# Loading x in seven chunks, with the first norm's mean and subtraction run chunk by chunk

### What is the reference?

```python
def _layernorm(x, axis=-1, eps=1e-05):
    m = jnp.mean(x, axis=axis, keepdims=True)
    v = jnp.var(x, axis=axis, keepdims=True)
    return (x - m) / jnp.sqrt(v + eps)
```

### Which lines change?

X is loaded in seven chunks, two transfers each (one for each half of the tokens), with one semaphore a chunk; the setup block no longer waits for them. In the first norm VectorE waits for a chunk, reduces it to its mean, scales it and subtracts it, before the next chunk; the loop is unrolled. The other norms keep the old form. Seven semaphores more are cleared in the last stage.

```diff
+            if arrived:
+                for i in range(NCH):
+                    g = bass.ts(i, G2)
+                    dve.wait_ge(arrived[i], 32)
+                    ch.done(nc.vector.tensor_reduce(mean[:, g], env.X[:, g, :], AX.X, ALU.add))
+                    ch.done(nc.vector.tensor_scalar(mean[:, g], mean[:, g], 1.0 / C, None, ALU.mult))
+                    nc.vector.tensor_tensor(xc[:, g, :], env.X[:, g, :], bc(mean[:, g], [P, G2, C]), ALU.subtract).then_inc(s["centered"], 1)
+            else:
...
-    norm_stage(env, "na_norm", 1e-6, env.xT)
+    norm_stage(env, "na_norm", 1e-6, env.xT, arrived=env.arrived)
...
-            for a in range(2):
-                sp.dma_start(Xv[:, a], x[a]).then_inc(s["loaded"], 16)
-            sp.wait_ge(s["loaded"], ONE + 32)
+            for i in range(NCH):
+                for a in range(2):
+                    sp.dma_start(Xv[:, a, i * CG:(i + 1) * CG], x[a][:, i * CG:(i + 1) * CG]).then_inc(env.arrived[i], 16)
...
-            for sem in [env.seated, env.blanked, env.spared] + env.put:
+            for sem in [env.seated, env.blanked, env.spared] + env.put + env.arrived:
```

More of the change, by code:

```diff
@@ L150, in keep_busy, with norm_stage @@
         nc.tensor.matmul(ps, env.ident[:, :], env.X[:, 0:8, :].rearrange("p t c -> p (t c)"), start=True, stop=True)
-def norm_stage(env, name, eps, xT, renorm=False, std2_all=None, steps=None):
+def norm_stage(env, name, eps, xT, renorm=False, std2_all=None, steps=None, arrived=None):
     nc = env.nc
@@ L183, in _ @@
             ch = Count(dve, s["chain"])
[L184 to L188, removed]
+            if arrived:
[6 more added lines that the diff above has]
+            else:
+                ch.done(nc.vector.tensor_reduce(mean[:, :], env.X[:, :, :], AX.X, ALU.add))
+                ch.done(nc.vector.tensor_scalar(mean[:, :], mean[:, :], 1.0 / C, None, ALU.mult))
+                with dve.Fori(0, NCH) as i:
+                    g = bass.ts(i, G2)
+                    nc.vector.tensor_tensor(xc[:, g, :], env.X[:, g, :], bc(mean[:, g], [P, G2, C]), ALU.subtract).then_inc(s["centered"], 1)
             ch.total, ch.base, ch.n = ch.n, ch.n, 0
@@ L2969, in setup_stage @@
     with Stage(env, "setup") as st:
-        s = st.sems("loaded cleared made")
+        s = st.sems("cleared made")
         block = st.open_block()
@@ L3021, in program @@
         env.spared = ctx.enter_context(nc.semaphore("spared"))
+        env.arrived = [ctx.enter_context(nc.semaphore(f"arrived{i}")) for i in range(NCH)]
         env.put = [ctx.enter_context(nc.semaphore(f"put{b}")) for b in range(2)]
```

### What did one profiled run look like?

One profiled execution on the slowest core, in us unless ns is written; L12 is line 12 of the kernel. 1 busy time (PEld: TensorE's weight loads), 2 busy tenths in 40 slices (PEclk: granted clock), 3 DMA queues, 4 the chain that ended last, 5 costly groups with the idle time before them and its releaser, 6 DMA issues. The chain is left out here.

```text
span 3934.2 us, 52460 instructions
## 1 busy us (share of the span) xinstructions
PE 2851.4 (72%) x17099; PEld 1469.9 (37%) x17100; DVE 2337.9 (59%) x2782; ACT 1322.8 (34%) x1835; POOL 575.0 (15%) x767
## 2 busy tenths in 40 slices
PE   4399999999947654001999993788857486598997
PEld 3145445454536523000333331566632344222222
DVE  4799888888644645300666665677763705355554
ACT  2211111111024321000555552455633201477775
POOL 0000000000000003875455552100000100000000
PEclk8699999999979975555999996899978797799998
DMA  4600000000020019201000002000000000100001
GB/s 75 138 3 5 2 5 2 5 5 3 5 38 0 0 37 62 69 26 41 25 28 27 28 28 75 12 0 0 0 9 0 14 0 0 28 0 0 0 0 33
DMA packets 157655, 81.63 MB, mean 21 GB/s; under 512 B 126242, under 2 KB 147284, under 8 KB 156436
## 3 DMA queue, kind: packets, MB, share of 16 engines
q1 hardware_dynamic: 144148, 66.79, 9.1%
q0 software_dynamic: 13440, 13.99, 1.1%
HBM read 45.90 MB, written 34.84 MB: 21 GB/s over the span
## 5 line engine op out<-in xcount | busy, mean ns | idle before, releaser
L919 PE MATMUL na_psO<-xT,ident 128*128 128x448 f32 x1470 | 606.6, 569 | 59.4 <-DVE xT L726 59.3
L1934 DVE SCALAR_TENSOR_TENSOR gated_hid<-gated_psL,gated_undo,gated_sl 128x512 f32<-128x512 f32 x280 | 209.9, 749 | 411.6 <-ACT gated_sl L1892 405.9
L919 PEld LDWEIGHTS na_psO<-xT,ident 128*128 128x128 f32 x1470 | 291.3, 200 | 352.5 <-issue 264.7
L2961 DVE TENSOR_TENSOR gelu_hid<-gelu_gate,gelu_act 128x896 f32<-128x896 f32 x224 | 244.1, 1092 | 223.8 <-PE gelu_psY L2871 121.4
L722 DVE TENSOR_TENSOR xT<-na_sc,na_v 128x2800 f32<-128x2800 f32 x105 | 322.5, 3071 | 39.3 <-PE na_psO L919 35.1
L2929 ACT ACTIVATE gelu_act<-gelu_psU,gelu_b,gelu_undo 128x896 f32<-128x896 f32 x224 | 245.2, 1098 | 104.5 <-PE gelu_psU L2888 104.4
L1892 ACT ACTIVATE gated_sl<-gated_psU,gated_undo 128x512 f32<-128x512 f32 x280 | 192.4, 687 | 237.9 <-PE gated_psL L1816 237.9
L1766 POOL DMA_INDIRECT gated_y_rows<-gated_yr,gated_to x224 | 216.4, 966 | 214.6 <-DVE gated_yr L1924 161.6
L844 ACT ACTIVATE na_sc<-na_psS 128x392 f32<-128x392 f32 x105 | 52.1, 498 | 575.8 <-PE na_psS L907 575.8
L1816 PE MATMUL gated_psU<-gated_xs,gated_w 128*128 128x512 f16 x672 | 203.4, 385 | 34.1 <-DVE gated_hid L1934 33.4
L1564 POOL DMA_INDIRECT gated_sorted_x<-gated_in_rows,gated_in_seat x196 | 209.7, 1070 | 112.6 <-issue 112.6
(11 more groups left out here) (523 smaller groups left out, 4818.1 us busy)
## 6 DMA issues: line engine op xcount, KB each, us to landing
gated_sorted_x<-gated_in_blank SPq DMA_DIRECT2D x1, 7392.0 KB, 23.6
gated_xr<-gated_sorted_x SPq DMA_DIRECT2D x56, 132.0 KB, 2.1
gated_out_y<-gated_y_rows SPq DMA_DIRECT2D x14, 448.0 KB, 6.1
gated_y_rows<-gated_yr,gated_to POOLq DMA_INDIRECT x224, 2.1
na_rows_o<-na_turned SPq DMA_DIRECT2D x60, 56.0 KB
na_rows_v<-na_qkv_rows SPq DMA_DIRECT2D x14, 224.0 KB, 3.1
xT<-na_rows_v SPq DMA_DIRECT2D x8, 392.0 KB, 16.8
gated_sorted_x<-gated_in_rows,gated_in_seat POOLq DMA_INDIRECT x196, 2.2
```

Source lines behind the costliest of these rows:

```text
L919: last = nc.tensor.matmul(psO[parity][:, 0:HD * W], env.ident[:, :], ring[b][:, l].rearrange("p c j -> p (c j)"), start=(kr == 0 and l == ...
L1934: nc.vector.scalar_tensor_tensor(hid[k][j][:, :], psL[j % 2][:, :], undo3[:, :], sl[j % 2][:, :], ALU.mult, ALU.mult).then_inc(s["prod"], 1)
L2961: nc.vector.tensor_tensor(hid[k % 2][:, :, :], gate[(t * NE + e) % 2][:, :, :], act_out[k % 2][:, :, :], ALU.mult).then_inc(s["prod"], 1)
```

### How long did it take before?

| what | us |
| --- | --- |
| median of three runs | 3942.08 (3938.62 to 3942.55) |
| the profiled execution's own time | 3936.23 |
| its span in the profile | 3934.2 |
| VectorE busy over the span | 2337.9 |
| TensorE busy over the span | 2851.4 |
| issue of the two loads of X (SyncE) | 7.61, from 4.61 |
| first instruction of VectorE | 22.08 |
| median time from issue to landing of one of the 14 stores of na_rows_v | 3.1 |
| start of the last variance reduction | 46.60 |

### Did it help?

New time over old: 0.9972, so close to no change.

The changed kernel takes 3929.45 us, the median of 7 runs (3923.21 to 3933.80), against 3941.95 us before (7 runs, 3936.08 to 3942.55). The ratio is 0.9972, with a 95% interval from 0.9962 to 0.9983. The profiled execution took 3927.04 us with a span of 3925.3 us (3936.23 and 3934.2 before).

What follows compares the result with a forecast made beforehand. One chain was taken to hold the first 48 us: load, setup block, VectorE, with ScalarE setting the pace between. Variance ending 10.9 us earlier gave 3942.08 - 10.9 = about 3931 us, between 3926 and 3937.

Steps and rivals of the forecast that it cites:

- The block waits for landing; taking that away lets VectorE start earlier.: Setup block: it ended only when all of x had landed, with VectorE starting at 22.08 us; the change removes that wait.
- Fourteen issues take about 8.8 us and VectorE starts near 14 us.: Setup block: two issues took 1.26 us, so fourteen end at 13.4 us, and VectorE starts near 14.
- A chunk costs VectorE about 2.2 us, and data keep ahead of it.: First norm: mean, scaling, subtraction and waits take about 2.2 us per chunk; seven chunks end near 29.4 us.
- ScalarE's 2.23 us per chunk run beside VectorE, one chunk behind.: First norm: ScalarE's table load of 1.28 us and square of 0.95 us per chunk overlap VectorE's chunks.
- The variance reductions take at most 7.6 us.: First norm: seven variance reductions behind the last subtraction end near 36.8 us, 10.9 us earlier.
- All stages behind are in series, so the gain reaches the end.: Behind the first norm's variance: all later stages follow in series, so the 10.9 us gain should reach the kernel's end.

### Why was the prediction right, and where a step missed?

The main cause: the first norm ends 7.1 us earlier (61.22 to 54.10 us), and every later stage is in series behind it. VectorE starts 4.1 us earlier, because the setup block no longer waits for x to land; 2.3 us come because ScalarE's squares run beside the means and subtractions; 0.8 us come with a higher granted clock of TensorE in the transposes at the norm's end (0.86 instead of 0.73 on average). With the finer load alone the norm ended only 0.7 us earlier, with the chunked norm alone 2.1 us. With the later loads issued inside the norm, VectorE started another 9.3 us earlier, the norm ended 9.2 us earlier still, and the kernel took 3922.50 us, 17.3 us under before in the same comparison (3939.80).

The forecast was 3931 us, in a range of 3926 to 3937, and faster by over 0.2% with a chance of 0.74. The kernel took 3929.45 us against 3941.95 (ratio 0.9972, 0.9962 to 0.9983), and 3930.79 against 3940.26 when timed again. The point came out nearer than its terms were: the forecast had the variance of the first norm end 10.9 us earlier, and it ended 6.4 us earlier (41.33 us instead of 47.69). The 0.8 us behind it were in no term.

- *The block waits for landing; taking that away lets VectorE start earlier.* Right in kind: it started at 17.98 us instead of 22.08, still released by the end of the block.
- *Fourteen issues take about 8.8 us and VectorE starts near 14 us.* This step failed. They took 12.99 us, and VectorE started 4.0 us later than forecast. The price, 0.63 us an issue, came from later stores of the next stage, between which SyncE waited for VectorE's rows. In the load the first issue took 0.45 us and the median one 0.97, about what 224 KB take at the 218 GB/s of the load. It is the data that pace it: at the end of every issue from the third on 2,140 to 2,330 packets of 256 bytes were still under way, and with twelve of the fourteen loads issued in the norm's block instead, the last issue still ended at 17.63 us (17.53 in the changed kernel). The trace of the kernel before had signs of it: of its two loads, equal in bytes, the first took 0.87 us to issue and the second 6.28, and among the first of those stores a pair of half the size took 2.43 us, one of the two 1.82, on SyncE's queue (start, duration).

```profile
77.91 2.43 SPq L641 DMA_DIRECT2D na_rows_k<-na_qkv_rows  x2
```

  The Trainium skill's page "Perfetto Trace Analysis", section "DMA Instruction — HWDGE (DVE, Sync)", says that the issuing engine is free again only when all descriptors of the transfer have been generated, and that more may be generated than the descriptor buffer holds. The trace agrees as far as it goes: the issue rows grow from 0.45 to 0.97 us once several loads are under way, and the last ends 3.0 us ahead of the last packet's landing.
- *A chunk costs VectorE about 2.2 us, and data keep ahead of it.* 2.33 us were measured; the scaling of 14 columns took 0.17 us, not 0.1, and each piece of the mean 1.08, not a seventh of 6.69. Over seven chunks that is 0.9 us more than forecast. In no timeline did a chunk after the first wait for data.
- *ScalarE's 2.23 us per chunk run beside VectorE, one chunk behind.* Right: the first table load began at 20.53 us, behind the first subtraction, and the last square ended at 36.75 us, while the variance reductions were running. The Trainium skill's page "ScalarE: Activation LUTs", section "What ACT_TABLE_LOAD costs", gives about 1283 ns for a table load and about 1380 ns more of drain at a switch to another set. The load agrees (1.28 us); here the same function was loaded each time, and the square began 0.01 us behind the load.
- *The variance reductions take at most 7.6 us.* 7.04 us were measured. The forecast's own sum gave them 7.4 (from 29.4 to 36.8 us).
- *All stages behind are in series, so the gain reaches the end.* Right in direction: with 6.7 us of extra work put into the norm, which then ended at 61.00 us, the kernel took 3936.60 us, 3.2 us under before in the same comparison; at the same mean clock (below) the two are level.

What the terms do not explain is a rest. The medians differ by 12.5 us in one comparison and 9.5 in the other, 2.4 to 5.4 us more than the 7.1 us of the norm, though 7.1 us lies inside both intervals (6.7 to 15.0 us and 6.3 to 13.4 us). The kernel before with nothing but the seven added semaphores was 4.0 us under before in its median (ratio 0.9991, 0.9982 to 1.0000), though its norm ended where that of before did. The rest goes with TensorE's clock: two executions of the changed kernel differed by about 12.7 us behind the norm, nearly all of it in TensorE's busy time, with mean granted clocks of 0.861 and 0.857 over the span. By an estimate from a straight line through the times and clocks of 121 runs, 0.001 of that clock is worth 2.4 us. Read at the same clock, the changed kernel is 7.3 us faster than before and the one with the semaphores alone is level with it (0.0 us), each with a standard error of 0.7 us. So the gain is that of the norm's end, and no part of it is seen in the semaphores. Why the runs of the changed kernel and of the semaphores alone had higher mean clocks (0.8605 and 0.8615 against 0.8600 of before) is not shown.

So the step that missed, the issue, cost about 4 us, and 0.8 us at the norm's end and a rest that goes with the clock stood in for it. Neither was in the forecast: that the time came out within 2 us of the point is luck, and what held is the direction, the earlier start and the squares beside the means.

### What carries over to other kernels?

Splitting a load into chunks pays only if the stage that uses them can start: here the block that issued the loads held its end until the last was issued, 13 us of issue for 14.7 us of data (fourteen times 1.05), and issuing only the first chunk's loads ahead of the block's end was worth another 7 to 8 us (3922.50 us against 3929.45 and 3930.79). Take the price of an issue from rows in which several transfers stand in the queue; here, once some 2,200 packets did, the issue went at the pace of the data. Look also at the packets that a cut makes: the same bytes in two loads of 1,024-byte packets were issued in 7.61 us, in fourteen loads of 256-byte packets in 12.99 us. And look for the engine that runs beside: the chunked mean gave ScalarE's squares something to run beside, worth 2.3 us though VectorE itself worked longer.

### What did the runs show of the hardware that was not expected?

- The issue of a 224 KB load took 0.45 us for the first and 0.97 us for the median of fourteen, and the fourteenth was issued at the same time (17.5 to 17.6 us) whether the issues stood in one block or were split over two. From the third issue on, each ended with 2,050 to 2,400 packets of 256 bytes under way; with packets of 1,024 bytes the second of two issues ended with 1,817.
- Both packet sizes landed at about 218 GB/s.
- Two executions of the same kernel differed by about 12.7 us behind the first norm, with the granted clock of TensorE over the whole span at 0.861 and 0.857: scatter larger than the gain in question, so that the trace's stage boundaries, which repeat within 0.2 us in the first norm, say more of the cause than the totals. Compared at the same mean clock, the times of six kernels against before agreed with those boundaries within 0.4 us.
